# First columns of the vertical scans written by GpSimd instead of VectorE

### What does this kernel compute?

```python
def step(prev, xs):
    xr, wr = xs
    new = jnp.maximum(wr * prev + xr, 0.0)
    return (new, new)
_, outs = jax.lax.scan(step, xT[0], (xT[1:], w_seq))
return jnp.concatenate([xT[:1], outs], axis=0)      # out[0] is the input itself, not clamped
...
ctx = jnp.concatenate([lc, rc, uc, dc], axis=1)     # left, right, up, down
out = jnp.einsum('bkhw,ck->bchw', ctx, conv_w) + conv_b[None, :, None, None]
return jnp.maximum(out, 0.0)
```

### What was edited?

VectorE is left with four scans a chunk: the two sum scans, then the two minimum scans. GpSimd waits for each sum scan, writes the zeros of the first column and counts `zeroed`, for which the minimum scan waits; it waits for each minimum scan, copies the first column of x back and counts `restored`. ScalarE (before it overwrites `xn`) and TensorE (before it reads S) now wait for `restored`. The counts of `step` go from 8 to 4 a chunk. GpSimd's program is written out for all 256 chunks, with no loop.

```diff
@@ -662,28 +662,21 @@
 NCH = QR // LN
-def scan_chunk(dve, n, xn, gate, S, M, step):
-    done = (n + 2) * 8
+def first_of(a, d):
+    at = d * (W - 1)
+    return a.rearrange("p (l k) -> p l k", k=W)[:, :, at:at + 1]
+def scan_chunk(dve, n, xn, gate, S, M, step, zeroed):
     fwd, bwd = slice(None), slice(None, None, -1)
     flat = lambda a, r: a[:, r]
     for d, r in ((0, fwd), (1, bwd)):
         dve.tensor_tensor_scan(flat(S[:, d, :], r), flat(gate[d], r), flat(xn, r), 0.0, ALU.mult, ALU.add).then_inc(step, 1)
-    for d, at in ((0, 0), (1, W - 1)):
-        dve.wait_ge(step, done + 1 + d)
-        dve.memset(S[:, d, :].rearrange("p (l k) -> p l k", k=W)[:, :, at:at + 1], 0.0).then_inc(step, 1)
     for d, r in ((0, fwd), (1, bwd)):
-        dve.wait_ge(step, done + 3 + d)
-        last = dve.tensor_tensor_scan(flat(M[:, d, :], r), flat(gate[d], r), flat(S[:, d, :], r), 0.0, ALU.mult, ALU.min)
-        last.then_inc(step, 1)
-    for d, at in ((0, 0), (1, W - 1)):
-        dve.wait_ge(step, done + 5 + d)
-        first = lambda a: a.rearrange("p (l k) -> p l k", k=W)[:, :, at:at + 1]
-        dve.tensor_copy(first(S[:, d, :]), first(xn)).then_inc(step, 1)
+        dve.wait_ge(zeroed, n * 2 + 1 + d)
+        dve.tensor_tensor_scan(flat(M[:, d, :], r), flat(gate[d], r), flat(S[:, d, :], r), 0.0, ALU.mult, ALU.min).then_inc(step, 1)
 def mix_directions(nc, ps, S, M, w_pos, w_neg, first, extra=None):
@@ -721,7 +714,8 @@
         img_full, img_out = [sem(f"img_full{i}") for i in range(2)], [sem(f"img_out{i}") for i in range(2)]
         gate_full = [sem(f"gate_full{i}") for i in range(4)]
         coef_ready, xn_ready, step, mixed, evac = sem("coef_ready"), sem("xn_ready"), sem("step"), sem("mixed"), sem("evac")
+        zeroed, restored = sem("zeroed"), sem("restored")
         def move(sp, b, q, u, store, sem):
             tile = img[q:q + P - Q + 1:Q, u, :, :]
@@ -743,7 +737,7 @@
                     for k in range(NCH):
-                        sp.wait_ge(step, (b * NCH + k) * 8 + 16)
+                        sp.wait_ge(step, (b * NCH + k) * 4 + 8)
                         load_gates((k + 3) % 4, (k + 3) % NCH)
                         if not first and k in STORE_AT:
                             sp.wait_ge(evac, b * NCH + 4)
@@ -791,7 +785,7 @@
                     act.wait_ge(coef_ready, b + 1)
                     act.wait_ge(img_full[u], b * 32 + (64 - 32 * u))
                     for k in range(NCH):
-                        act.wait_ge(step, (b * NCH + k) * 8 + 8)
+                        act.wait_ge(restored, (b * NCH + k) * 2 + 2)
                         act.activation(xn[:, k % 2, :].rearrange("p (l r) -> p l r", r=H),
                                        img[:, u, :, k * LN:(k + 1) * LN].rearrange("p h l -> p l h"),
                                        ACT.Identity, scale=coef[:, u, 0:1], bias=coef[:, u, 1:2]).then_inc(xn_ready, 1)
@@ -810,7 +804,7 @@
             @block.vector
             def _(dve):
-                dve.sem_inc(step, 16)
+                dve.sem_inc(step, 8)
                 with dve.Fori(0, NB // 2) as pair:
                     for k in range(2 * NCH):
                         n = pair * (2 * NCH) + k
@@ -818,7 +812,18 @@
                         dve.wait_ge(gate_full[k % 4], pair * (16 * NCH) + 32 * (k // 4 + 1))
                         dve.wait_ge(mixed, n + 1)
                         scan_chunk(dve, n, xn[:, k % 2, :], [gt[:, k % 4, d, :] for d in range(2)],
-                                   S[:, k % 2, :, :], M[:, k % 2, :, :], step)
+                                   S[:, k % 2, :, :], M[:, k % 2, :, :], step, zeroed)
+            @block.gpsimd
+            def _(pool):
+                pool.sem_inc(restored, 4)
+                for n in range(NB * NCH):
+                    for d in range(2):
+                        pool.wait_ge(step, 4 * n + 9 + d)
+                        pool.memset(first_of(S[:, n % 2, d, :], d), 0.0).then_inc(zeroed, 1)
+                    for d in range(2):
+                        pool.wait_ge(step, 4 * n + 11 + d)
+                        pool.tensor_copy(first_of(S[:, n % 2, d, :], d), first_of(xn[:, n % 2, :], d)).then_inc(restored, 1)
             @block.tensor
             def _(pe):
@@ -826,7 +831,7 @@
                 with pe.Fori(0, NB) as b:
                     for k in range(NCH):
                         n = b * NCH + k
-                        pe.wait_ge(step, n * 8 + 24)
+                        pe.wait_ge(restored, n * 2 + 6)
                         pe.wait_ge(evac, n + 1)
                         mix_directions(nc, ps[:, k % 4, :, :], S[:, k % 2, :, :], M[:, k % 2, :, :],
                                        t["w_dir"], t["w_neg"], 2).then_inc(mixed, 1)
```

### What does the profiler show before the change?

The page is one execution under the profiler, slowest core; times in us unless marked ns, Lnnn a source line. Parts: engine busy times, 40 slices in busy tenths (PEclk is TensorE's granted clock), DMA queues, the critical chain, the costliest instruction groups (busy, mean ns, idle before and its releaser), DMA issues. The chain is left out here.

```text
span 9694.8 us, 269037 instructions
## 1 busy us (share of the span) xinstructions
PE 7406.0 (76%) x117190; PEld 3844.0 (40%) x117190; DVE 7587.4 (78%) x6601; ACT 3990.7 (41%) x2886; POOL 1031.1 (11%) x1557
## 2 busy tenths in 40 slices
PE   8868885888888888555577677767779488888887
PEld 4553332333333333111244344434446245555554
DVE  7647776999999999799688788868852577777773
ACT  4410002444444444233345445535532455555553
POOL 0001110000000000000011111111100022222222
PEclk9979997999999999766689889979989799999999
DMA  9769997788788797666699788878979489989998
GB/s 325 243 188 350 350 316 172 222 208 242 219 223 230 210 240 219 167 179 178 155 253 255 201 242 252 251 195 253 257 182 236 86 164 173 170 166 169 170 174 130
DMA packets 1445059, 2087.96 MB, mean 215 GB/s; under 512 B 720966, under 2 KB 1091084, under 8 KB 1366924
## 3 DMA queue, kind: packets, MB, share of 16 engines
q1 hardware_dynamic: 1227404, 1534.59, 61.5%
q0 software_dynamic: 165632, 512.34, 20.6%
q10 hardware_dynamic: 51712, 37.76, 1.3%
HBM read 1390.67 MB, written 693.64 MB: 215 GB/s over the span
## 5 line engine op out<-in xcount | busy, mean ns | idle before, releaser
L700 PE MATMUL ve_ps<-ve_S,held_w_dir 128*128 128x512 f32 x2048 | 1147.9, 644 | 495.1 <-DVE ve_S L686 495.1
L1147 PE MATMUL sd_ps_d<-sd_tile,sd_diag 32*32 32x510 f32 (+1 forms) x27648 | 1077.2, 656 | 512.3 <-DMA sd_tile<-x 491.8
L675 DVE TENSOR_TENSOR_SCAN ve_S<-ve_gate,ve_xn 128x1024 f32<-128x1024 f32 x512 | 1145.5, 2279 | 73.8 <-DMA ve_gate<-gates 45.9
L1032 DVE TENSOR_TENSOR_SCAN sd_S<-sd_gate,sd_xn 128x2048 f32<-128x2048 f32 x256 | 1131.6, 4420 | 56.7 <-PE sd_ps L1105 46.9
L681 DVE TENSOR_TENSOR_SCAN ve_M<-ve_gate,ve_S 128x1024 f32<-128x1024 f32 x512 | 1145.4, 2279 | 2.9 <-DVE ve_S L678 2.8
L1036 DVE TENSOR_TENSOR_SCAN sd_M<-sd_gate,sd_S 128x2048 f32<-128x2048 f32 x256 | 1132.8, 4425 | 8.8
L701 PE MATMUL ve_ps<-ve_M,held_w_neg 128*128 128x512 f32 x2048 | 1114.9, 628 | 0.0
L1605 PE MATMUL ga_ps<-ga_rows,ga_w_att 32*32 32x512 f32 x28672 | 1019.8, 618 | 114.2 <-DMA ga_rows<-maps 88.1
L784 ACT ACTIVATE ve_img<-ve_ps 128x1024 f32<-128x1024 f32 x256 | 492.2, 1923 | 1327.7 <-PE ve_ps L701 1327.7
L1147 PEld LDWEIGHTS sd_ps_d<-sd_tile,sd_diag 32*32 32x32 f32 x27648 | 567.9, 107 | 954.1 <-issue 768.2
L700 PEld LDWEIGHTS ve_ps<-ve_S,held_w_dir 128*128 128x128 f32 x2048 | 393.8, 202 | 1114.4 <-issue 610.7
(11 more groups left out here) (192 smaller groups left out, 10381.4 us busy)
## 6 DMA issues: line engine op xcount, KB each, us to landing
ve_gate<-gates SPq DMA_DIRECT2D x518, 512.0 KB, 5.6
sp_xin<-x SPq DMA_DIRECT2D x128, 1024.0 KB
iv_xin<-x SPq DMA_DIRECT2D x128, 1024.0 KB, 12.7
x<-iv_xin POOLq DMA_DIRECT2D x128, 1024.0 KB, 8.7
ve_img<-x SPq DMA_DIRECT2D x64, 2048.0 KB
pb<-ve_img SPq DMA_DIRECT2D x64, 2048.0 KB
sd_x_in<-x SPq DMA_DIRECT2D x512, 256.0 KB, 5.1
sd_pb_in<-pb SPq DMA_DIRECT2D x512, 256.0 KB, 9.0
```

The costliest lines, as they stand in the source:

```text
L675: dve.tensor_tensor_scan(flat(S[:, d, :], r), flat(gate[d], r), flat(xn, r), 0.0, ALU.mult, ALU.add).then_inc(step, 1)
L700: nc.tensor.matmul(out, w_pos[:, first + d, :], S[:, d, e], start=(d == 0 and extra is None), stop=False)
L1032: dve.tensor_tensor_scan(order(S[:, d, :], d), order(g, d), order(xs, d), 0.0, ALU.mult, ALU.add).then_inc(step, 1)
L1147: last = nc.tensor.matmul(ps_d[C * j:C * j + C, q, :].rearrange("p (r w) -> p r w", w=W)[:, :, c0:c1], diag[C * q:C * q + C, 3 * dy + dx, ...
```

### How long did it take before?

| | before |
|---|---|
| time, median of 3 runs | 9681.6 us (9674.34 to 9689.42) |
| time of the profiled execution | 9696.44 us |
| its span | 9694.8 us |
| VectorE busy over the span | 7587.4 us (78%) |
| TensorE busy over the span | 7406.0 us (76%) |
| ScalarE busy over the span | 3990.7 us (41%) |
| GpSimd busy over the span | 1031.1 us (11%) |
| GpSimd busy from 1560 to 3970 us | 0.00 us |
| mean granted clock of TensorE | 0.887 |

### Did it help?

Slower: a run takes 2.4% more time than it did.

The changed kernel takes 9914.9 us (median of 4 runs, 9913.31 to 9932.59), the kernel before 9683.1 us beside it. The ratio is 1.0244, with a 95% interval from 1.0226 to 1.0262: slower by 2.4%, some 232 us.

The account below looks back on a forecast made before the run. VectorE was taken to bound the vertical stage. From 9681.6 us, 118 us were taken off for its small writes and joints and 18 us added for waits on TensorE, giving 9582 us, range 9545 to 9645 us.

Parts of the forecast that it names:

- VectorE sets the pace of the stage: Vertical stage: VectorE's two sum and two minimum scans, with four small writes between, fill it from 1562.5 to about 3960 us.
- a chunk shrinks by 0.46 us: VectorE, vertical stage: four scans in a row take 8.76 us a chunk, not 9.22; 118 us saved over 256 chunks.
- GpSimd has time for what it takes over: GpSimd, vertical stage: each zero can be written during a scan, within 2.2 us; a 128x1 memset was 104 ns.
- a few tenths later: TensorE, vertical stage: it starts a few tenths of a us later, behind the restored columns.
- Some 18 us come back through TensorE: Vertical stage: VectorE waits for TensorE only in chunks in which the granted clock falls; 18 us allowed.
- The 7.6 us of TensorE work a chunk: Vertical stage: TensorE is busy 327 of 400 us, 7.6 us a chunk, against a VectorE period of 8.8 us.
- The strongest way to a slower kernel: Vertical stage: zeros wait for scan ends, VectorE for GpSimd; 0.8 us exposed against 0.46 saved, 9769 us; slower outcomes 0.09.

### Why was the prediction wrong?

The kernel was forecast at 9582 us (9545 to 9645, faster) and took 9914.9 us. The main cause: GpSimd's copy of the first column is held until the VectorE scan beside it ends (2103 ns, against 189 ns beside an idle VectorE), so TensorE starts 2 us late in every second chunk, and in the 4.4 us for which it is then idle its granted clock falls to half. With the copies replaced by writes, and nothing else changed, the kernel took 9504.9 us, 161 us less than the kernel before. With the copies in place and TensorE kept busy in the gap by useless matmuls it took 9616.3 us. The kernel before took 9666.2 us beside these two; the changed kernel was not run beside them, and its ratio of 1.0244 would put it at 9902 us. So the saving on VectorE was worth 161 us; the held copy by itself took 9616.3 - 9504.9 = 111 us of them back; and the clock took 9902 - 9616.3 = 286 us more. The profiled executions bear these sums out. From its first to its last sum scan the stage took 2388.6 us before the change, 2229.7 us with writes, 2338.6 us with the gap filled and 2610.8 us with the change: steps of 159, 109 and 272 us.

The steps of the prediction:

- *VectorE sets the pace of the stage, and without its small writes and the joints between them and the scans a chunk shrinks by 0.46 us.* Right in mechanism, with the size too small. With writes in place of copies a chunk took 8.73 us (8.76 us forecast), and the time fell by 161 us (118 us forecast). The term was taken from one clean chunk of 9.22 us; the mean of the stage before was (3948.9 - 1562.5) / 255 = 9.36 us, since chunks with waits are in it. The largest of these waits, 3.0 to 3.3 us each, stand at the seven turns of VectorE's loop of 32 chunks; they make 21.6 us, and with writes in place of copies all seven were gone. The prediction had no term for them.
- *GpSimd has time for what it takes over, as a memset was 104 ns.* Here it failed. The zeros cost 105 ns, as said, and no minimum scan waited. But the price of a memset was carried over to a copy, and the copy took 2103 ns beside a scan and 189 ns beside an idle VectorE. Issued 1 us later into the scan, behind two useless memsets, it took 1162 ns and ended with the scan. The prediction then let TensorE start "a few tenths later"; it started 2.3 us behind the chunk's scans in every second chunk.
- *Some 18 us come back through TensorE, in chunks in which its clock falls.* The path was the right one and the size wrong by a factor of twenty: VectorE waited 369.0 us for TensorE. With writes in place of copies it waited 1.5 us, so the 18 us were too much without the held copy and far too little with it. The 7.6 us of TensorE work a chunk was taken as fixed, with the clock's falls in it. But the clock changed with the schedule. All 251 mixes (a mix is TensorE's work on one chunk) behind a gap of 1.60 us ran at full clock, and all 128 behind a gap of 4.4 us or more ran in part at half clock. In the kernel before, 64 of the 158 behind a gap of 2.1 to 2.2 us did. One of these, from its windows (stretch, length, busy of PE, PEld, DVE, ACT, POOL with instructions, then granted clock, DMA share, GB/s):

```profile
2704.30:2711.40 7.10, 7.10 (x16) 2.95 (x16) 7.04 (x6) 2.09 (x1) 0.00 (x0) 1.00 0.79 217
2711.50:2713.50 2.00, 0.00 (x0) 0.00 (x0) 2.00 (x4) 1.94 (x2) 0.00 (x0) 1.00 1.37 218
2713.50:2717.30 3.80, 3.78 (x5) 1.65 (x6) 3.80 (x2) 2.09 (x1) 0.00 (x0) 0.55 1.37 218
```

- *The strongest way to a slower kernel, at 9769 us: GpSimd reaches SBUF only while no scan runs, and the zeros hold up the minimum scans.* Half of it is what happened. It holds for the copy and not for the memset, so the hold-up was not on VectorE's own chain, where it was looked for, but on TensorE's. It had a chance of at most 0.09, which was too small for something that no row of before bore on: GpSimd did nothing from 1560 to 3970 us.

Two pages of the Trainium skill bear on this. "SBUF — State Buffer", section "SBUF: two separate sides", says that VectorE and GpSimd share one pair of SBUF ports as an exclusive lock, and that a VectorE operation with two SBUF inputs blocks a GpSimd operation only if that one reads SBUF. The trace agrees: each scan has two SBUF inputs (gate and x, or gate and S), the reading copy was held to the scan's end, and memsets of 128x4 and 128x448 took 105 and 472 ns beside scans. "TensorE: Matmul & The Clock Gate", section "HAM oscillation — how this bites in real kernels", tells of a kernel in which waits between bursts of matmuls made every burst start at the lower clock. The trace agrees: 0.50 in the first 4 us behind such a gap here, and 1.00 once the gaps were filled.

Left open: of the seven waits at the turns of VectorE's loop in the kernel before, five, 15.7 us in all, were for nothing that the profile shows; it puts the other two down to ScalarE. With the copies left on VectorE and the zeros on GpSimd, waits of about 3 us stood at the same seven turns. With all small work gone from VectorE and TensorE in time, none did, and with only the zeros left on it VectorE waited for TensorE there (2.25 us, as in its other late chunks). No run tells why. That it is the reading of SBUF that holds the copy, and no other difference to a memset, rests on the Trainium skill's rule above: no other GpSimd operation that reads was run. Whether a copy back on ScalarE would keep the 161 us was not tried.

### What carries over to other kernels?

Before small work is moved to GpSimd beside a busy VectorE, ask whether it reads SBUF, and look at both prices: here 128x4 written cost 0.1 us beside a scan, and 128x4 copied cost the rest of the scan, up to 2.1 us. Ask next who waits for it, as slack that looks sufficient at full clock may not be: follow the delay to the engine behind, see how long that one then stands idle, and price its next burst with part of it at half clock (here 9.2 us and not 7.0 us for a mix). A test that fills the gap with useless matmuls separates the cost of the delay from that of the clock in one run.

### What did the runs show of the hardware?

- More work made the kernel faster: four useless matmuls in every second chunk (456.7 us busy in all, by the profile) took it from 2.4% slower than the kernel before to 0.5% faster, with the clock from 2500 to 2900 us at 1.00 in place of 0.87.
- Scans in a row overlap: four of them, 2.27 us each, start 2.18 us apart, so a chunk of four took 8.73 us.
- The loss kept itself up in a rhythm of two chunks: the wait that a late TensorE causes leaves VectorE idle, the copy then takes 0.19 us, and the next chunk is in time. Of the 512 copies 384 were long and 128 short.
